# Attention over 48 units: the row-maxima copy issued by ScalarE, another order of SyncE's copies, the setup recut

### Which function is being tuned?

```python
def _mha(x, kv, Wq, Wk, Wv, mask, causal):   # mask broadcast over heads
    Q = jnp.einsum('bsd,hdk->bhsk', x, Wq) * mask
    K = jnp.einsum('bsd,hdk->bhsk', kv, Wk) * mask
    V = jnp.einsum('bsd,hdk->bhsk', kv, Wv) * mask
    energy = jnp.einsum('bhsk,bhtk->bhst', Q, K)
    lengths = jnp.sum(energy[:, :, 0, :] != 0, axis=-1)
    energy = jnp.where(cols >= lengths[:, :, None, None], -jnp.inf, energy)
    if causal:
        energy = jnp.where(cols[None, :] > cols[:, None], -jnp.inf, energy)
    score = softmax(energy / sqrt(dk))
    return jnp.einsum('bhst,bhtk->bhsk', score, V) * mask

x1 = layernorm(x + _mha(x, x, ..., mask0, causal=True))          # SELF
x2 = layernorm(x1 + _mha(x1, context, ..., mask1, causal=False)) # CROSS
z = (relu(x2 @ fc1_w.T + fc1_b) * mask0) @ fc2_w.T + fc2_b   # masked again by mask0
x3 = layernorm(x2 + z)
out = layernorm(attention(x3, context) @ W_o.T + b_o + x3)       # OUTER, no length mask
```

### What does the change do?

In the steady step, the copy of the row maxima is issued by ScalarE at the end of its step, and SyncE's step becomes spread of u+3, packed of u+4, length of u+4, store. On PE the three products of the first row of scores move from behind all attend and score products to behind the first pair; on VectorE the three length operations move ahead of the fourth maximum. In the setup, GpSimd sets the constant rows of one slot first and those of the others between the first steps, the two causal masks come behind that, VectorE clears the value tile in two parts, and the loads of weights and rows move in part to ScalarE's queue.

```diff
...
@@ -270,7 +271,8 @@
 
             return tail_norm(w, 2 if layer_of(w) == CROSS else 1)
 
-        N_POOL_EARLY, N_POOL_SETUP, N_DVE_SETUP = 1, 8, 4
+        N_IDENT, N_IOTA, N_POOL_SETUP, N_DVE_SETUP = 1, 2, 5, 4
+        N_SPECIAL_SETS, EARLY_V_SLOTS = 3, 2
 
         def v_slot(unit):
 
@@ -436,6 +438,7 @@
                 attend(u, 0)
                 score(ahead, 0)
                 tail(before_2, 0)
+                first_scores(last_front)
                 attend(u, 1)
                 score(ahead, 1)
                 front_transpose(front)
@@ -445,14 +448,13 @@
                 attend(u, 3)
                 score(ahead, 3)
                 tail(before_2, 2)
-                first_scores(last_front)
                 values(u)
                 transpose_negmax(ahead)
                 project_qk(front)
                 project_v(front)
                 transpose_o(u)
 
-            pe.wait_ge(pool_setup, N_POOL_EARLY)
+            pe.wait_ge(pool_setup, N_IDENT)
             front_transpose(0)
             project_qk(0)
             project_v(0)
@@ -507,6 +509,15 @@
                     act.wait_ge(last.sem, last(before))
                 nc.scalar.copy(negmax_T[:, :], nm_T_ps).then_inc(negmax_T_ready.sem, 1)
 
+            def put_negmax(u):
+                if not exists(u):
+                    return
+                i = slot_of(u)
+                act.wait_ge(negmax_T_ready.sem, negmax_T_ready(u))
+                act.dma_start(
+                    spread[NEGMAX_ROWS:NEGMAX_ROWS + 2, i, :, :, 0, :].rearrange("p j q s -> p (j q) s").bitcast(F32),
+                    negmax_T[:, :].bitcast(F32)).then_inc(negmax_done[i].sem, 16)
+
             def high_parts(f):
 
                 if not exists(f):
@@ -525,7 +536,7 @@
                 act.wait_ge(v_done.sem, v_done(f))
                 act.wait_ge(pv_done.sem, pv_done(plus(f, -V_SLOTS)))
                 if f < V_SLOTS:
-                    act.wait_ge(v_zeroed, 2)
+                    act.wait_ge(v_zeroed, 2 if f < EARLY_V_SLOTS else 4)
                 nc.scalar.copy(v_aug[:, v_slot(f), :, :].rearrange("p x (b c) -> p x b c", c=V_STEP)[:, :, :, 0:DK],
                                v_ps.rearrange("p (x b k) -> p x b k", b=PAIR, k=DK)).then_inc(v_ready.sem, 1)
 
@@ -542,6 +553,7 @@
                 evacuate_o(u)
                 high_parts(front)
                 evacuate_v(front)
+                put_negmax(plus(u, LOOK))
 
             def clear_spread(i):
                 nc.scalar.copy(spread[:, i, :, :, :, :].rearrange("p j q a s -> p (j q a s)"),
@@ -550,11 +562,18 @@
             act.wait_ge(warmed, 2)
             nc.scalar.copy(warm[:, 1:2], warm[:, 0:1])
             step(-AHEAD)
+            step(1 - AHEAD)
             clear_spread(1)
-            step(1 - AHEAD)
+            step(2 - AHEAD)
             clear_spread(3)
+            step(3 - AHEAD)
+            act.dma_start(rows_sb[:, :, :], rows.unsqueeze(0).broadcast_to([128, N_ROWS, D])).then_inc(rows_in, 16)
+            act.dma_start(fc1_bias_sb[:, :], fc1_bias).then_inc(rows_in, 16)
+            step(4 - AHEAD)
+            act.dma_start(w_sb[:, LAYERS:N_WEIGHTS, :], weights[:, LAYERS:N_WEIGHTS, :]).then_inc(weights_in_2, 16)
+            step(0)
             act.wait_ge(rows_in, 16 * 2)
-            for n in range(2 - AHEAD, UNITS + 2):
+            for n in range(1, UNITS + 2):
                 step(n)
 
 
@@ -744,15 +763,15 @@
                 attention_out(before, 4)
                 maxima(ahead, 2)
                 attention_out(before, 5)
+                length_mask(last_front, 0)
                 attention_out(before, 6)
+                length_mask(last_front, 1)
+                length_mask(last_front, 2)
                 maxima(ahead, 3)
-                length_mask(last_front, 0)
                 split_maxima(ahead, 0)
-                length_mask(last_front, 1)
+                prepare(last_front, SELF, 0)
                 split_maxima(ahead, 1)
-                length_mask(last_front, 2)
                 attention_out(before, 7)
-                prepare(last_front, SELF, 0)
                 prepare(next_front, CROSS, 0)
                 tail_out(before_2, 1)
                 prepare(next_front, CROSS, 1)
@@ -764,27 +783,35 @@
                 tail_out(before_2, 5)
                 attention_out(u, 1)
 
-            def clear_spread(i):
-                nc.vector.memset(spread[:, i, :, :, :, :].rearrange("p j q a s -> p (j q a s)").bitcast(F32),
+            def clear_spread(i, js):
+                nc.vector.memset(spread[:, i, js, :, :, :].rearrange("p j q a s -> p (j q a s)").bitcast(F32),
                                  0.0).then_inc(zeroed[i], 1)
 
+            def clear_v(slots, done):
+                nc.vector.memset(v_aug[:, slots, :, :].rearrange("p b x c -> p (b x c)"), 0.0).then_inc(v_zeroed, 1)
+                dve.wait_ge(v_zeroed, done + 1)
+                nc.vector.memset(v_aug[:, slots, :, :].rearrange("p b x (h c) -> p (b x h) c", c=V_STEP)[:, :, DK:DK + 1],
+                                 1.0).then_inc(v_zeroed, 1)
+
             nc.vector.memset(ones[:, :], 1.0).then_inc(dve_setup, 1)
-            clear_spread(0)
-            dve.wait_ge(pool_setup, N_POOL_EARLY)
+            clear_v(slice(0, EARLY_V_SLOTS), 0)
+            dve.wait_ge(pool_setup, N_IDENT)
             nc.vector.tensor_copy(ident_r[:, :], ident[:, :]).then_inc(dve_setup, 1)
             nc.vector.tensor_copy(ident_b[:, :], ident[:, :]).then_inc(dve_setup, 1)
             nc.vector.tensor_reduce(head_mask[:, :], ident[:, :].rearrange("p (k h) -> p h k", h=H), AX_X,
                                     ALU.add).then_inc(dve_setup, 1)
+            clear_spread(0, slice(0, PAIR))
             step(-AHEAD)
-            nc.vector.memset(v_aug[:, :, :, :].rearrange("p b x c -> p (b x c)"), 0.0).then_inc(v_zeroed, 1)
-            dve.wait_ge(v_zeroed, 1)
-            nc.vector.memset(v_aug[:, :, :, :].rearrange("p b x (h c) -> p (b x h) c", c=V_STEP)[:, :, DK:DK + 1],
-                             1.0).then_inc(v_zeroed, 1)
+            clear_spread(0, slice(PAIR, BLOCKS))
+            dve.wait_ge(pool_setup, N_IOTA)
             step(1 - AHEAD)
-            clear_spread(2)
+            clear_v(slice(EARLY_V_SLOTS, V_SLOTS), 2)
+            step(2 - AHEAD)
+            clear_spread(2, slice(0, BLOCKS))
+            for n in range(3 - AHEAD, 0):
+                step(n)
             dve.wait_ge(rows_in, 16 * 2)
-            dve.wait_ge(pool_setup, N_POOL_SETUP)
-            for n in range(2 - AHEAD, UNITS + 3):
+            for n in range(0, UNITS + 3):
                 step(n)
 
 
@@ -858,52 +885,55 @@
                 tail_rstd(plus(u, -2))
                 zero_length(plus(u, AHEAD - 1))
 
+            def set_specials(i):
+
+                special = packed[SPECIAL:128, i, :, :, :].bitcast(F32)
+                nc.gpsimd.memset(special.rearrange("p q a s -> p (q a s)"), 0.0).then_inc(special_set, 1)
+                pool.wait_ge(special_set, N_SPECIAL_SETS * i + 1)
+                nc.gpsimd.memset(special[0:BLOCKS + 2, :, 1, :], 1.0).then_inc(special_set, 1)
+                pool.wait_ge(special_set, N_SPECIAL_SETS * i + 2)
+                nc.gpsimd.memset(special[0:BLOCKS, :, 0, :], -BIG).then_inc(special_set, 1)
+                pool.wait_ge(special_set, N_SPECIAL_SETS * i + 3)
+
             nc.gpsimd.memset(warm[:, :], 0.0).then_inc(warmed, 1)
             nc.gpsimd.memset(zero_sb[:, :], 0.0).then_inc(warmed, 1)
             nc.gpsimd.memset(ident[:, :], 0.0).then_inc(pool_zeros, 1)
             pool.wait_ge(pool_zeros, 1)
             nc.gpsimd.affine_select(out=ident[:, :], in_=ident[:, :], compare_op=ALU.not_equal, fill=1.0, base=0,
                                     pattern=[[-1, 128]], channel_multiplier=1).then_inc(pool_setup, 1)
-            nc.gpsimd.memset(bias_rows[:, :, :].rearrange("p a m -> p (a m)"), 0.0).then_inc(pool_zeros, 1)
+            nc.gpsimd.iota(iota_t[:, :], pattern=[[1, S]], base=0, channel_multiplier=0,
+                           allow_small_or_imprecise_dtypes=True).then_inc(pool_setup, 1)
+            nc.gpsimd.memset(minus_half[:, :], -0.5).then_inc(pool_setup, 1)
+            pool.wait_ge(pool_setup, 3)
+            pool.wait_ge(warmed, 2)
+            set_specials(0)
             nc.gpsimd.memset(future_s[:, :], 0.0).then_inc(pool_zeros, 1)
             nc.gpsimd.memset(future_t[:, :], 0.0).then_inc(pool_zeros, 1)
-            nc.gpsimd.iota(iota_t[:, :], pattern=[[1, S]], base=0, channel_multiplier=0,
-                           allow_small_or_imprecise_dtypes=True).then_inc(pool_setup, 1)
+            nc.gpsimd.memset(bias_rows[:, :, :].rearrange("p a m -> p (a m)"), 0.0).then_inc(pool_zeros, 1)
             pool.wait_ge(pool_zeros, 4)
             nc.gpsimd.affine_select(out=future_s[:, :], in_=future_s[:, :], compare_op=ALU.is_ge, fill=-BIG,
```

(58 more changed lines are left out.)

### Where does the old version spend its time?

How to read it: one execution, slowest core, us unless ns; L and a number is a source line. 1 busy time by engine, 2 the same in 40 slices (tenths; PEclk the granted TensorE clock), 3 DMA queues, 4 the chain that set the end, 5 groups by cost and what they waited for, 6 DMA issues and landing times.

```text
span 380.0 us, 9352 instructions
## 1 busy us (share of the span) xinstructions
PE 298.6 (79%) x2848; PEld 204.9 (54%) x2848; DVE 296.1 (78%) x1112; ACT 194.1 (51%) x484; POOL 89.4 (24%) x164
## 2 busy tenths in 40 slices
PE   2136799889789888879778889788888878888873
PEld 1123356456456656656555656556566666665552
DVE  7264568779779789788869799789998888978664
ACT  2451254455555564555545665465655546565461
POOL 9920001101102112121212121121222223242333
PEclk9999789999989999999989999999999999999897
DMA  7257626446456456456456456456464555646200
GB/s 212 57 146 204 151 84 149 118 129 155 118 141 142 119 141 144 119 141 142 123 136 143 129 141 150 118 132 175 114 164 132 157 148 123 160 139 152 110 18 27
DMA packets 51698, 50.35 MB, mean 132 GB/s; under 512 B 6209, under 2 KB 45250, under 8 KB 51650
## 3 DMA queue, kind: packets, MB, share of 16 engines
q1 hardware_dynamic: 51650, 49.77, 51.3%
HBM read 3.61 MB, written 1.05 MB: 12 GB/s over the span
## 4 chain that ended last, share of the span: by engine, by line
PE 24%; SPq 23%; DVE 21%; DMA 15%; issue 9%; POOL 4%; ACT 2%; POOLq 0%; DVEq 0%; ACTq 0%
DMA spread<-packed 15%; SPq L918 11%; SPq L944 10%; DVE negmax L591 10%; PE score L351 5%; PE attend L377 4%; PE qk_bank L317 3%; PE attend L380 2%; PE score L354 2%; PE attend L364 2%; PE o_bank L405 1%; PE o_bank L395 1%; PE qk_bank L314 1%; DVE xs L656 1%; DVE scaled L651 1%
## 5 line engine op out<-in xcount | busy, mean ns | idle before, releaser
L591 DVE TENSOR_REDUCE negmax<-score 128x4 f32<-128x512 f32 x192 | 130.6, 685 | 37.1 <-PE score L354 22.0
L481 ACT ACTIVATE probs<-attend 128x512 f32<-128x512 f32 x192 | 114.7, 601 | 39.6 <-PE attend L380 21.0
L351 PE MATMUL score<-spread,packed 128*128 128x512 f32 x192 | 98.9, 516 | 33.4 <-DMA spread<-packed 27.5
L377 PE MATMUL attend<-spread,packed 128*128 128x512 f32 x192 | 95.2, 497 | 0.7 <-ACT probs L481 0.7
L351 PEld LDWEIGHTS score<-spread,packed 128*128 128x128 f32 x192 | 38.7, 202 | 55.9 <-DMA spread<-packed 35.7
L508 ACT CAST negmax_T<-attend 32x128 fp32r<-32x128 f32 x48 | 12.2, 255 | 85.5 <-PE attend L364 85.5
L395 PE MATMUL o_bank<-probs,v_aug 128*32 128x128 f32 x1536 | 52.3, 277 | 0.0
L395 PEld LDWEIGHTS o_bank<-probs,v_aug 128*32 128x32 f32 x1536 | 39.1, 110 | 8.0 <-issue 3.7
L797 POOL TENSOR_TENSOR rstd<-var_eps,minus_half 128x1 f32<-128x1 f32 x32 | 18.7, 583 | 104.4 <-DVE var_eps L647 104.4
L377 PEld LDWEIGHTS attend<-spread,packed 128*128 128x128 f32 x192 | 37.9, 198 | 6.3 <-ACT probs L481 2.3
L612 DVE TENSOR_TENSOR parts<-qk_bank,parts 128x256 fp32r<-128x256 f32 x48 | 20.7, 431 | 21.8 <-ACT parts L520 21.3
(11 more groups left out here) (87 smaller groups left out, 489.7 us busy)
## 6 DMA issues: line engine op xcount, KB each, us to landing
spread<-packed SPq DMA_DIRECT2D x192, 128.0 KB, 2.7
packed<-parts SPq DMA_DIRECT2D x144, 128.0 KB, 3.4
out_dram<-xs SPq DMA_DIRECT2D x16, 64.0 KB, 1.7
spread<-negmax_T SPq DMA_DIRECT2D x48, 16.0 KB
rows_sb<-rows_dram SPq DMA_DIRECT2D x1, 704.0 KB, 6.0
w_sb<-weights_dram SPq DMA_DIRECT2D x1, 576.0 KB, 4.7
packed<-len_mask SPq DMA_DIRECT2D x32, 8.0 KB
xs<-x_dram SPq DMA_DIRECT2D x1, 512.0 KB, 4.6
```

The source lines that it names most:

```text
L351: last = nc.tensor.matmul(dst[:, :], packed[:, i, q, 0, :], spread[:, i, :, q, 1, :], start=True, stop=l != SELF)
L377: last = nc.tensor.matmul(dst[:, :], packed[:, i, q, 1, :], spread[:, i, :, q, 0, :], start=True, stop=l != SELF)
L481: nc.scalar.activation(probs[:, q, :], attend_bank[q % 2][:, :], ACT.Exp, scale=float(DK) ** -0.5).then_inc(exp_done.sem, 1)
L591: nc.vector.tensor_reduce(negmax[:, :].rearrange("p (j q) -> p j q", q=QUADS)[:, :, q], score_bank[q % 2][:, :].rearrange("p (j t) -> p j ...
```

### What were the times without the change?

| what | before |
| --- | --- |
| time, median of 3 runs (lowest to highest) | 380.44 us (380.07 to 380.92) |
| the profiled execution's own time, its span | 381.81 us, 380.0 us |
| granted TensorE clock, mean | 0.97 |
| busy PE, DVE, ACT, POOL | 298.6, 296.1, 194.1, 89.4 us |
| DMA queue q1, share of 16 engines' span | 51.3% |
| chain that ended last, largest shares | PE 24%, SyncE's queue 23%, DVE 21%, DMA 15% |

### Faster or slower?

The kernel now needs 7.3% more time.

The changed kernel took 409.21 us (408.99 to 410.7), the kernel before 380.68 us in the same comparison: a ratio of 1.0729, 95% interval 1.0641 to 1.0818. It is slower by some 28.5 us. The direction was as forecast, the size was not: 388 us had been predicted, at most 398.

A forecast was written before the change was run, and what follows sets the result against it. The prediction took SyncE's own loop of issues and the last packed landing as the bound, 7.3 us a unit against 6.95. 380.4 + 16.5 (loop) - 9 (setup) = 388 us, range 367 to 398 us.

The forecast's parts named there:

- the mechanism that the prediction named: On SyncE, with spread first, a unit's packed copies directly precede its spread copies, so SyncE must stand until they land.
- the size of SyncE's loop: SyncE's steady step: 7.3 us a unit against 6.95 us, 0.35 us more, some 16.5 us lost over 47 units.
- no price for the length copy: On SyncE, the length copy issued behind the packed copies can only lengthen the loop; in the setup its landing counts nothing.
- The way out that the prediction kept open: SyncE's last packed copy lands well under 3 us, loop within 6.95 us, only setup gain left: 371 us; faster 0.33.
- The setup's term: Setup: one slot of five costs about a fifth of GpSimd's 11.3 us fills; first score some 9 us sooner than 30.05.
- The earlier lengths bring nothing else.: Steady step: earlier first-row products and lengths keep the length copy off SyncE's path and bring no other gain.
- The maxima copy: Steady step: the change takes this copy, and its wait for ScalarE, from SyncE; no separate gain was given.

### Why was the prediction right in its direction and wrong in its size?

**The main cause.** The change is 28.5 us slower because SyncE now issues a unit's packed copies and its length copy directly ahead of that unit's spread copies, and has to stand each time until they have landed: 108 us of waiting in 50 waits, which the kernel before did not have. Exchanging these two issues in the kernel before, and nothing else, took it from 380.3 to 422.4 us; exchanging them back in the changed kernel took it from 409.2 to 381.4 us. This was the mechanism that the prediction named.

**The step that failed: the size of SyncE's loop.** The prediction put the loop at 7.3 us a unit: four spread issues 2.46, two of three packed issues 1.33, the last packed landing 3.4, gaps 0.1, and no price for the length copy. Against 6.95 us for a unit before, that made 0.35 us a unit, 16.5 us in all. It measured 7.90 against 6.98, which is 0.92 us a unit, 43 us in all. SyncE's queue in the changed kernel, averaged over the units whose spread copies come next, shows the terms (us):

| unit | spread issues | gaps | packed issues | length issue | standing for the landing | loop |
| --- | --- | --- | --- | --- | --- | --- |
| outer (16) | 2.54 | 0.12 | 2.12 | none | 2.87 | 7.65 |
| cross (16) | 2.53 | 0.15 | 2.11 | 0.69 | 2.41 | 7.89 |
| self (15) | 2.68 | 0.21 | 2.14 | 0.68 | 2.46 | 8.17 |

Two things were undersized. The first is the loop's own terms: without any length copy it is 7.65 us, 0.35 us more than the prediction put. Half of that is the landing. From the start of the third packed issue to the next spread issue it is 3.57 us on average, where the prediction took the median over all packed copies, 3.4 us. A loop that turns 47 times adds up averages, and some long landings lift these: in the trace of before the third packed copies landed in 3.46 us at the median and in 3.59 us on average. The other half is spread issues, packed issues and gaps, each a little longer than the row that was taken. The second is the length copy. The prediction had said that it can only lengthen the loop, and gave it no price, since the earlier lengths were to keep it off the path. It is on the path: 32 of the 50 waits, 67.8 of the 108 us, end with its landing. Its issue and the standing behind it come to 3.10 us (cross) and 3.14 us (self) where the standing without it is 2.87 us, so it adds 0.23 to 0.27 us in 31 of the 47 units. It is 8 KB, but it is issued behind the packed copies: issued at 176.66 us, it let SyncE go on at 179.72 us. The self units have another 0.25 us in longer spread issues and gaps. Averaged over all units the loop's own terms make 0.35 us, the length copy some 0.16 and the self units' rest some 0.08 of what was missing. All three kernels with the spread copies first (the change, the change with the lengths put back, and the kernel before with this order alone) ran at the same 7.90 to 7.94 us a unit, whatever else they had.

The way out that the prediction kept open, a landing well under 3 us without spread copies behind it, did not come: the packed copies landed in 3.5 us at the median, before in 3.4.

The Trainium skill, "DMA: Bandwidth & Descriptors", section "Rules for kernel authors", says to issue a copy early, compute, and wait on its semaphore late, so that its fixed cost is overlapped. The trace agrees: before, one whole step lay between a unit's packed copies and its spread copies and SyncE waited for none of them; after, nothing lay between and it waited 108 us. The section "Anatomy of one DMA — SWDGE (gpsimd) path" of that page puts the fixed cost at about 2.0 us, mostly for the confirmation of the last byte. That is told of copies issued by GpSimd; the 2.4 us that SyncE stood behind an 8 KB copy of its own queue lie a little above it, but with the packed copies still under way, and no run here shows such a copy by itself.

**The setup's term.** It was put at 9 us, a fifth of GpSimd's fills instead of all of them. In the trace the first spread copies came 14.0 us sooner and the first score 14.7 us sooner. GpSimd's rows explain most of that: one slot's constant rows took 0.95, 0.52 and 0.52 us instead of 4.36 us and three times 2.23 us for five slots. Of the 14.0 us, 1.9 us come from the order: with the order exchanged alone the first spread copies started at 23.05 instead of 24.94 us. What the head start is worth depends on what sets the pace behind it. With SyncE's loop in charge, units follow at a fixed distance and the head start comes out at the end: between the two kernels with the spread copies first and the lengths behind, the recut setup and ScalarE's issuing together made 12.4 us (422.4 to 410.0), and the first spread copies start 12.0 us sooner. With the packed copies first, the recut setup alone gave 5.3 us (380.3 to 375.1), and its head start shrank from 13.9 us at the second unit to 7.8 us at the fourth. So the term was right in sign and too small for this kernel by some 3 us. Its error ran against the loop's and brought the forecast nearer to the measured time by luck: with 12.4 us in its place the sum would have been 384.5 us.

**"The earlier lengths bring nothing else."** In the changed kernel that holds: with them put back it took 410.0 us instead of 409.2. It holds only because SyncE sets the pace. With the packed copies first, moving them ahead costs 15 us (375.1 to 389.8, and 365.8 to 381.4 with the maxima copy on ScalarE), since the length operations stand in front of the fourth maximum on VectorE and PE's transpose waits 37.9 us for the maxima instead of 19.3 us; the first-row products, moved with them, also make PE wait 9.4 us for GpSimd. The two were not moved apart.

**The maxima copy.** The prediction gave its move to ScalarE no gain of its own; the copy only drops out of SyncE's loop. With the spread copies first that holds: the loop was 7.94 us with the maxima copy on SyncE and 7.90 to 7.92 us without it, though no run moved it apart from the setup in this order. With the packed copies first it was the best part of the change, 9 us (375.1 to 365.8). Together with the recut setup it makes a kernel 14 us faster than the one before; the order and the lengths are what turned the whole into a loss.

### What carries over to other kernels?

When a queue issues in order and the second of two dependent copies waits for the first, put the other unit's copies between them; with nothing between, the queue stands for the whole landing, and that wait repeats in every unit. Price such a loop by the last landing in it, small copies at its end included, and multiply by the number of units. A part of a change that measures as nothing while another part sets the pace is not shown to be harmless: here the same move of the lengths made no difference under one order and cost 15 us under the other.

### What did the runs show of the hardware?

The small copy was not the cheap one to stand for: SyncE stood 2.4 us behind a length copy of 8 KB and 2.9 us behind the last of three copies of 128 KB, both counted from the end of the issue. This does not show that 8 KB alone take 2.4 us. The last packed copy had landed only 0.2 us before SyncE went on, and where another copy was issued between the packed copies and the length copy, SyncE stood 2.0 us behind the latter.

One small operation of VectorE took seven times its usual time. In the setup of the kernel before, the mask of lengths of the first unit took 2.43 us; its median is 0.33 us. GpSimd was filling a spread slot from 17.32 us on, for 3.52 us; first VectorE's rows, then GpSimd's:

```profile
18.29 0.15 DVE L627 RECIPROCAL len_inverse<-length 16x1 f32<-16x1 f32 x1
18.48 2.43 DVE L632 TENSOR_SCALAR len_mask<-iota_t,length,len_inverse 16x128 fp32r<-16x128 f32 x1
```

```profile
17.32 3.52 POOL L890 MEMSET spread<- 128x4096 f32 x1
```

The operation ends at 20.91 us, the fill at 20.84 us. It is no single accident: in the kernel with the order exchanged alone, which has the same setup, that mask took 2.43 us again. After the change the fill starts at 18.78 us, behind the first masks, and no mask took longer than 0.42 us. The Trainium skill, "SBUF — State Buffer", section "Terms", says that VectorE and GpSimd share a pair of ports that is locked for a whole instruction, and that the other is blocked for that time. The mask's rows agree with it, but not every VectorE operation is held up so. The reciprocal ahead of the mask took its usual 0.15 us under the same fill, and after the change VectorE's own clearing of a slot ran beside the fill for 1.7 us and took 3.47 us, as it did before without one (21.27 us, 3.47 us):

```profile
16.98 3.47 DVE L787 MEMSET spread<- 128x4096 f32 x1 [0.80 <-issue]
```

What sets the mask apart from these is not shown, and no run took the fill away alone.
